# Weight loads moved to a second issuing queue, and the context features paired two to a partition

### What does this kernel compute?

```python
# x (2,1024,256)  ctx_768 (2,77,192)  mask (2,77)
def xattn(x, context, mask, W_q, W_k, W_v, W_o, b_o):      # 8 heads of 64
    q = (x @ W_q).reshape(b, n, 8, 64)
    k = (context @ W_k).reshape(b, j, 8, 64)
    v = (context @ W_v).reshape(b, j, 8, 64)
    sim = einsum("bihd,bjhd->bhij", q, k) * 64 ** -0.5
    sim = where(mask[:, None, None, :], sim, max_neg)
    out = einsum("bhij,bjhd->bihd", softmax(sim), v).reshape(b, n, 512)
    return out @ W_o + b_o
def ffn(x, fast_b, w_fc, w_proj, u, v, gate):              # hidden 1024
    h = bitlinear(x, w_fc) + gate * (x @ v.T @ fast_b.T @ u.T)
    r = maximum(h, 0.0)
    return bitlinear(r * r, w_proj)
x = x + tanh(g_xattn[0]) * xattn(layernorm(x), ctx_768, mask, W_q, W_k, W_v, W_o, b_o)
x = x + tanh(g_ffn[0]) * ffn(layernorm(x), ...)
```

### What does the change do?

Three loads (query, value and first FFN weights) are issued by ScalarE at the head of its list, before its first activation. The key weights come in one transfer, with features 2p and 2p+1 on partition p (one piece of 4 KB for each partition); the value weights are laid out the same way. The transposes of the context take even and odd features, so that the two halves of the sum still match the weights. The mask row is now issued behind the first token block.

```diff
             sp.dma_start(ctx_sb[0:J], context.rearrange("b j c -> j b c")).then_inc(ctx_in, 16)
-            wk_view, half = w_k.rearrange("(k p) n -> p k n", p=CH), INNER // 2
-            sp.dma_start(wk_sb[:, :, 0:half], wk_view[:, :, 0:half]).then_inc(wk_in, 16)
-            sp.dma_start(wk_sb[:, :, half:INNER], wk_view[:, :, half:INNER]).then_inc(wk_late_in, 16)
-            sp.dma_start(mask_row[:], mask.rearrange("(a b) j -> a b j", a=1)).then_inc(mask_in, 16)
-            sp.dma_start(wq_sb[:], w_q.rearrange("(k p) n -> p k n", p=P)).then_inc(wq_in, 16)
+            sp.dma_start(wk_sb[:], w_k.rearrange("(p k) n -> p k n", p=CH)).then_inc(wk_in, 16)
             sp.dma_start(x_sb[:, 0, 0:2].rearrange("p t d -> p (t d)"), x_dram[0, :, 0:2 * D]).then_inc(x_in[0], 16)
             sp.dma_start(x_sb[:, 0, 2:TT].rearrange("p t d -> p (t d)"), x_dram[0, :, 2 * D:TT * D]).then_inc(x0_late_in, 16)
-            sp.dma_start(wv_sb[:], w_v.rearrange("(k p) n -> p k n", p=CH)).then_inc(wv_in, 16)
-            sp.dma_start(wfc_sb[:], w_fc.rearrange("(p t) d -> p t d", t=KH)).then_inc(wfc_in, 16)
+            sp.dma_start(mask_row[:], mask.rearrange("(a b) j -> a b j", a=1)).then_inc(mask_in, 16)
...
+            act.dma_start(wq_sb[:], w_q.rearrange("(k p) n -> p k n", p=P)).then_inc(wq_in, 16)
+            act.dma_start(wv_sb[:], w_v.rearrange("(p k) n -> p k n", p=CH)).then_inc(wv_in, 16)
+            act.dma_start(wfc_sb[:], w_fc.rearrange("(p t) d -> p t d", t=KH)).then_inc(wfc_in, 16)
             act.wait_ge(consts_ready, 2)
...
+            ctx_by_parity = ctx_sb[:].rearrange("j b (p k) -> j b k p", k=2)
             for k in range(2):
                 for b in range(B):
                     at = P * (B * k + b)
-                    last = pe.transpose(banks[0][0:CH, at:at + J], ctx_sb[0:J, b, CH * k:CH * k + CH], ident[0:J, 0:J])
+                    last = pe.transpose(banks[0][0:CH, at:at + J], ctx_by_parity[0:J, b, k], ident[0:J, 0:J])
...
             key_chunks(0)
-            pe.wait_ge(wk_late_in, 16)
             key_chunks(1)
```

More of the change, by code:

```diff
@@ L171, in block_kernel @@
         x_in = [sem(f"x_in{s}") for s in range(NS)]
-        x0_late_in, wk_late_in, warm_ready = map(sem, ("x0_late_in", "wk_late_in", "warm_ready"))
+        x0_late_in, warm_ready = map(sem, ("x0_late_in", "warm_ready"))
         ctx_in, wq_in, wk_in, wv_in, wo_in, bo_in, mask_in = map(
```

### What did one profiled run look like?

How to read it: one execution, slowest core, us unless ns; L and a number is a source line. 1 busy time by engine, 2 the same in 40 slices (tenths; PEclk the granted TensorE clock), 3 DMA queues, 4 the chain that set the end, 5 groups by cost and what they waited for, 6 DMA issues and landing times.

```text
span 182.3 us, 3263 instructions
## 1 busy us (share of the span) xinstructions
PE 173.4 (95%) x1172; PEld 155.9 (86%) x1172; DVE 150.5 (83%) x302; ACT 103.4 (57%) x242; POOL 103.0 (57%) x108
## 2 busy tenths in 40 slices
PE   7899999999999978999999999999999999999892
PEld 7768997799887847999998779999987899988792
DVE  4687989899999999986489999865599896649974
ACT  4275897663287958722196984511969920238800
POOL 6870589999598982534139474342294833415500
PEclk9999999999999999999999999999999999999999
DMA  5979600000000000000200000001100000030003
GB/s 142 312 267 383 254 16 2 4 0 0 0 4 0 2 0 0 4 0 2 103 15 0 0 2 4 0 0 63 56 0 0 2 4 0 0 119 0 0 0 115
DMA packets 4392, 8.53 MB, mean 47 GB/s; under 512 B 814, under 2 KB 2521, under 8 KB 4249
## 3 DMA queue, kind: packets, MB, share of 16 engines
q1 hardware_dynamic: 4377, 8.33, 13.1%
HBM read 6.23 MB, written 2.10 MB: 46 GB/s over the span
## 4 chain that ended last, share of the span: by engine, by line
PE 39%; DVE 26%; issue 9%; DMA 7%; SPq 6%; ACT 6%; POOL 5%; DVEq 0%; ACTq 0%; POOLq 0%
DMA x_sb<-in_x_dram 7%; PE ps_o L1271 5%; PE ps_o L1270 5%; DVE r_lo L823 5%; PE ps_s L1228 3%; PE ps_s L1229 3%; PE ps_s L1230 3%; DVE row_sum L797 3%; DVE neg_max L785 3%; PE ps_t L1177 3%; PE ps_t L1164 2%; DVE r_lo L1110 2%; DVE probs L792 2%; PE ps_s L1271 2%; PE ps_s L1270 2%
## 5 line engine op out<-in xcount | busy, mean ns | idle before, releaser
L389 POOL TENSOR_TENSOR square<-relu 128x512 f32<-128x512 f32 x21 | 26.1, 1247 | 6.1 <-ACT relu L510 5.9
L1244 PE MATMUL ps_h<-x2nT_hi,w1T 128*128 128x512 f32 x56 | 23.3, 416 | 1.1 <-ACT relu L510 1.1
L382 POOL TENSOR_TENSOR probs<-probs,inv_sum 128x616 f32<-128x616 f32 x12 | 15.5, 1293 | 14.4 <-DVE inv_sum L804 9.9
L1245 PE MATMUL ps_h<-x2nT_lo,w1T 128*128 128x512 f32 x56 | 22.1, 395 | 0.0
L823 DVE TENSOR_TENSOR r_lo<-square,r_hi 128x512 fp32r<-128x512 f32 x24 | 21.9, 924 | 0.0
L394 POOL TENSOR_TENSOR x_sb<-y_scaled,x_sb 128x256 f32<-128x256 f32 x12 | 8.8, 737 | 23.1 <-DVE y_scaled L830 23.1
L1270 PE MATMUL ps_o<-w2T,r_hi 128*128 128x256 f32 x72 | 18.1, 286 | 0.0
L1271 PE MATMUL ps_o<-w2T,r_lo 128*128 128x256 f32 x72 | 17.7, 282 | 0.0
L482 ACT ACTIVATE x2nT_hi<-ps_t 128x512 fp32r<-128x512 f32 x8 | 4.4, 595 | 22.3 <-PE ps_t L1164 22.3
L510 ACT ACTIVATE relu<-ps_h,scale 128x512 f32<-128x512 f32 x24 | 16.4, 685 | 1.0 <-PE ps_h L1248 0.9
L531 ACT ACTIVATE r_hi<-relu 128x512 fp32r<-128x512 f32 x24 | 15.1, 628 | 0.3
(11 more groups left out here) (237 smaller groups left out, 577.9 us busy)
## 6 DMA issues: line engine op xcount, KB each, us to landing
x_sb<-in_x_dram SPq DMA_DIRECT2D x3, 512.0 KB, 12.0
out_dram<-x_sb SPq DMA_DIRECT2D x3, 512.0 KB, 2.6
wfc_sb<-in_L_ffn_w_fc_dram SPq DMA_DIRECT2D x1, 1024.0 KB, 8.9
wproj_sb<-in_L_ffn_w_proj_dram SPq DMA_DIRECT2D x1, 1024.0 KB, 11.9
wq_sb<-in_L_xattn_W_q_dram SPq DMA_DIRECT2D x1, 512.0 KB, 4.8
x_sb<-in_x_dram SPq DMA_DIRECT2D x2, 256.0 KB, 5.7
wo_sb<-in_L_xattn_W_o_dram SPq DMA_DIRECT2D x1, 512.0 KB, 10.5
out_dram<-x_sb SPq DMA_DIRECT2D x4, 128.0 KB, 1.9
```

The source lines that it names most:

```text
L389: pool.tensor_tensor(square[:, m % RING], relu[:, m % RING], relu[:, m % RING], ALU.mult).then_inc(square_done, 1)
L1244: pe.matmul(ps, w1T[:, k, m], x2nT_hi[:, k], start=(k == 0), stop=False)
L1245: pe.matmul(ps, w1T[:, k, m], x2nT_lo[:, k], start=False, stop=False)
```

### How long did it take before?

| what | before |
|---|---|
| time, median of 3 runs (lowest to highest) | 184.56 us (183.77 to 184.81) |
| the profiled execution: its own time / its span | 184.06 us / 182.3 us |
| PE busy | 173.4 us, 95% |
| DVE busy | 150.5 us, 83% |
| ACT busy | 103.4 us, 57% |
| POOL busy | 103.0 us, 57% |
| loads and stores | 4392 packets, 8.53 MB |

### What happened to the run time?

The edit cost 2.6% of the run time.

| what | before | after |
|---|---|---|
| time, median of 4 runs (lowest to highest) | 184.48 us (183.77 to 184.81) | 188.89 us (188.70 to 189.75) |
| ratio to before | | 1.0259, 95% interval 1.0221 to 1.0298 |
| span of the profiled execution | 182.3 us | 186.9 us |
| first product of query weights and keys starts | 8.86 us | 12.88 us |
| first scores start | 16.02 us | 21.18 us |

The kernel became 4.4 us slower. The spans differ by 4.6 us, and 4.5 us of that stand at the last row of the table: the loss is made in the first 21 us and carried to the end. In the experiment that moves only the mask, one run of 12, at 187.27 us and a lower granted clock, counts in the median and the range but not in the ratio.

The account below looks back on a forecast made before the run. No engine is full in the set-up; a chain through DMA, GpSimd, VectorE and TensorE sets its end. A delay of 0.9 to 1.1 us minus 0.58 gives a loss of 0.3 to 0.5, so 185.0 us, range 183.8 to 186.4.

Parts of the forecast that it names:

- only 0.85 us could be won, from the waits for the query weights and the later token blocks: Set-up: earlier issue and larger pieces end TensorE's 0.27 us and VectorE's 0.58 us waits, 0.85 us at most.
- the 0.58 us wait for the later blocks: VectorE's wait for later token blocks, which would then have landed; its part is given back against the 0.9 to 1.1 us.
- the late mask sets the loss, through GpSimd's clears: GpSimd's list after the mask, three clears within it, delays rstd to 12.8 us; normalising about 1.1 us, scores some 0.9 later.
- the mask would land at 8.2 us, because ScalarE's queue takes an equal share of the bytes: Mask behind 1.04 MB of SyncE's queue; with ScalarE's equal share about 2.07 MB pass first, landing 8.2 us instead of 4.6.
- in parallel with the longer delay: Context, sharing DMA engines with the query weights, may land later, but beside the longer mask delay; no size added.

### Why was the prediction wrong?

The prediction was 185.0 us, a loss of about 0.5 us, with 186.4 us as its upper end; measured were 188.89 us against 184.48 before.

**The main cause, as the runs show it:** the loads issued from ScalarE (query, value and first FFN weights) share the DMA engines with SyncE's. Key weights needed at 4.9 us came at 6.5 us, TensorE stood idle twice (0.45 us for the context, 0.95 us for the key weights), and after this idle time it ran at half rate until about 11.9 us instead of 4.8 us. In the traces the first query-key product came 4.02 us later: 1.69 us from the late start, 2.33 us from the rate. With these loads back on SyncE's queue, the mask back in its place and the new layout kept, the kernel took 184.69 us against 184.62 before (0.9996, 0.9956 to 1.0036). With the second queue alone, layout and mask as before, it took 190.62 us (1.0302, 1.0243 to 1.0362). Second queue and new layout together, with the mask in its old place, took 188.16 us (1.0173), and the late mask adds the last 0.7 us.

Step by step:

- **That only 0.85 us could be won, from the waits for the query weights and the later token blocks:** right. Both waits are gone after the change, and the 0.58 us wait for the later blocks gave its part back: the scores start 5.16 us later, the first read of the later blocks 4.49 us later.
- **That the late mask sets the loss, through GpSimd's clears:** the mechanism is there, the weight was wrong. With the mask alone behind the first token block the kernel took 184.98 us against 184.04 (1.0052, 1.0026 to 1.0079). In the changed kernel it accounts for the last 1.14 us ahead of the scores. With the mask alone put back that stretch was 7.19 us again (7.16 before), and the kernel still took 188.16 us.
- **That the mask would land at 8.2 us, because ScalarE's queue takes an equal share of the bytes:** it landed at 11.9 us. While SyncE's queue moved the 1.04 MB ahead of the mask, ScalarE's moved all its 1.97 MB (the last of it issued at 1.72 us, in 9.6 us later). The DMA view of after, up to 11.4 us, when ScalarE's queue was through, gives packets, MB and share of the 16 engines' time by queue, q10 being ScalarE's and q1 SyncE's:

```profile
q10 hardware_dynamic: 528, 1.97, 53.7%
q1 hardware_dynamic: 866, 1.07, 31.4%
```

  Neither the bytes nor the engines' time were shared evenly: ScalarE's queue had 1.8 times the bytes and 1.7 times the time. Its packets are the larger ones, 3.7 KB against 1.2 KB (1.97 MB / 528, 1.07 MB / 866). The Trainium skill, "DMA: Bandwidth & Descriptors", section "Queues, rings and completion order", says that each DMA engine goes round robin between the queues it has work for, a packet at a time, a packet being there some 9 to 17 descriptors. Those are not the packets of the profile, whose 528 is about the number of single pieces in ScalarE's three loads (256 of 2 KB, 96 of 4 KB, 128 of 8 KB). By that rule turns of larger pieces move more bytes, and the trace agrees in the direction; the factor is not shown to come from it.
- **That context and key weights may come later "in parallel with the longer delay":** this is the step that failed. The key products stand in series ahead of the layernorm, not beside it, as VectorE copies them out before it starts the layernorm's sums: these started at 12.09 us instead of 8.23 us. The chain from the context over the key products to the first query-key product alone became 4.02 us longer.
- **What was left out altogether:** TensorE's rate. The prediction priced late weights by the wait alone. With three filler products (their result is read by nothing) taken out of the kernel before, and nothing else, TensorE stood idle for 0.51 us, ran all the key products and the 8 transposes at half rate, and the time was 185.43 us against 184.04 (1.0082, 1.0059 to 1.0106). The other way round, with the mask put back, three filler products more took the time from 188.16 to 186.44 us and the full rate came near 9.8 instead of 11.9 us; in the traces about half of that gain is the rate and the other half an earlier landing. The Trainium skill, "TensorE: Matmul & The Clock Gate", section "What's actually happening", has it as a rule that "the default state is throttled, and activity releases the throttle". These two runs agree: the moment of full rate moved with the idle time ahead of the key products.

What stays open: how much of the late release is owed to each of the two gaps, and whether the idle time or the smaller number of products in it is what counts, as taking filler out changes both. It is also not fixed by the gaps alone. In the kernel with only the mask moved TensorE had the same work and no gap up to 4.8 us, yet its products stayed at half rate until 6.9 us, where in the kernel before it ended near 4.8 us; with the new layout on one queue it was 6.9 us too, at a time of 184.68 us. So 0.7 to 0.8 us of the 4.02 us may be such scatter, as the trace of the kernel before shows an early rise. One trace for each kernel can't tell more; the medians hold that scatter.

### What carries over to other kernels?

A second issuing queue starts transfers earlier but added little here to what the DMA engines move (3.04 MB in the first 11.4 us against 2.87 MB before): what is needed first shares them with what is needed later, and the queue with the larger pieces got more of the bytes. Put on a second queue only what doesn't move at the same time as the first need, or issue it once that has landed. At the start of this kernel a late operand was paid twice, by the wait and by the slow products after it, so read the duration of the same product before and after, and not only the idle time; and keep a small transfer that frees an engine's list ahead of the large ones (worth 0.5 to 0.9 us here).

### What did the hardware show that was not expected?

- TensorE starts at half rate. The records of the filler products at the head of the two kernels take 421 ns each, and the one that the kernel before ran after the rise 274 ns. The granted clock in the profile's rows prints 1.00 for the whole stretch, before and after, so it doesn't show this; half the rate means the lower of the two levels, 1.2 GHz. Within one kernel the rate rose once in the set-up, near 4.8 us before and 11.9 us after.
- A VectorE operation on 128x2 numbers lasted 2.52 us in the changed kernel and 1.46 us in the kernel with the mask alone moved, 0.17 us otherwise. Both ended within 0.05 us of the end of GpSimd's clears (15.66 and 11.68 us), and not in between two clears. The layernorm sums of 128x256, which ran during a clear at 9.18 us in the latter kernel, kept their 0.75 us for two. The Trainium skill, "SBUF — State Buffer", section "SBUF: two separate sides", describes a port pair that GpSimd and some VectorE operations (those in a two-port mode, or with two inputs in SBUF) hold exclusively for a whole instruction, where "the other fully blocks". The stall fits it as far as one clear goes; that it lasted over the following clears is seen in the rows alone.
- The same 384 KB of key weights, issued at 1.2 us, landed 3.8 us later in one transfer with all loads on one queue, and 5.3 to 6.4 us later next to ScalarE's queue (three traces). In two transfers of 1 KB pieces next to it the second half came near 11.1 us (one trace).
